# In-projection in 64 units under the arrival of x, with in_w read once, in an eight-core state-space and feed-forward layer

**Profile.** One profiled execution on the slowest core, in us unless ns is written; L12 is line 12 of the kernel. 1 busy time (PEld: TensorE's weight loads), 2 busy tenths in 40 slices (PEclk: granted clock), 3 DMA queues, 4 the chain that ended last, 5 costly groups with the idle time before them and its releaser, 6 DMA issues.

```text
span 2852.8 us, 32104 instructions; the slowest of 8 cores (2843.9 to 2852.8 us)
## 1 busy us (share of the span) xinstructions
PE 2650.5 (93%) x13336; PEld 1232.9 (43%) x13336; DVE 715.0 (25%) x855; ACT 446.0 (16%) x521; POOL 169.1 (6%) x316
## 2 busy tenths in 40 slices
PE   1159898999999999999999999999999999999999
PEld 1134344444444444444444444444444444444454
DVE  3342113444354660130130030031031031022023
ACT  4462113343111321001101100100100100100100
POOL 1000010000000000000000000000000000000000
PEclk9979999999999999999999999999999999999999
DMA  7623342222322122311321321321221221321388
GB/s 176 143 67 67 59 80 50 42 42 44 91 40 45 19 48 37 52 30 30 56 34 30 52 38 23 56 41 23 52 41 19 52 45 23 52 41 19 60 230 278
DMA packets 63836, 173.11 MB, mean 61 GB/s; under 512 B 9936, under 2 KB 16080, under 8 KB 61136
## 3 DMA queue, kind: packets, MB, share of 16 engines
q0 software_dynamic: 46112, 112.25, 24.0%
q1 hardware_dynamic: 17584, 58.81, 6.3%
HBM read 262.30 MB, written 20.97 MB: 99 GB/s over the span
## 4 chain that ended last, share of the span: by engine, by line
PE 91%; DMA 4%; ACT 3%; issue 2%; DVE 1%; SPq 0%; DVEq 0%; ACTq 0%; POOLq 0%
PE pt_b L889 15%; PE pt_a L889 15%; PE pt_a L907 14%; PE pt_b L907 14%; PE pt_a L658 4%; PE pt_a L826 4%; PE pt_b L826 4%; PE pt_b L658 4%; PE pt_b L810 3%; DMA pool<-x 3%; PE pt_a L849 2%; PE pt_b L936 2%; PE pt_a L936 2%; PE pt_b L849 2%; PE pt_a L775 1%
## 5 line engine op out<-in xcount | busy, mean ns | idle before, releaser
L889 PE MATMUL pt_a<-bufB,pool 128*128 128x512 bf16 x2048 | 447.2, 379 | 0.0
L889 PE MATMUL pt_b<-bufB,pool 128*128 128x512 bf16 x2048 | 447.2, 379 | 0.0
L907 PE MATMUL pt_a<-pool 128*128 128x512 bf16 x1792 | 395.9, 379 | 0.0
L907 PE MATMUL pt_b<-pool 128*128 128x512 bf16 x1792 | 395.9, 379 | 0.0
L1128 DVE TENSOR_TENSOR bufA<-pt_a,bufA 128x2048 bf16<-128x2048 f32 x48 | 110.0, 2292 | 885.2 <-PE pt_a L907 885.2
L889 PEld LDWEIGHTS pt_b<-bufB,pool 128*128 128x128 bf16 x2048 | 200.7, 98 | 241.3
L889 PEld LDWEIGHTS pt_a<-bufB,pool 128*128 128x128 bf16 x2048 | 200.1, 98 | 241.9
L907 PEld LDWEIGHTS pt_b<-pool 128*128 128x128 bf16 x1792 | 175.5, 98 | 211.3
L907 PEld LDWEIGHTS pt_a<-pool 128*128 128x128 bf16 x1792 | 175.2, 98 | 211.6
L1245 ACT ACTIVATE pool<-pt_a,b_c 128x2048 bf16<-128x2048 f32 x32 | 63.0, 1968 | 1140.9 <-PE pt_a L889 1140.8
L1128 DVE TENSOR_TENSOR bufA<-pt_b,bufA 128x2048 bf16<-128x2048 f32 x48 | 110.0, 2292 | 220.8 <-PE pt_b L907 220.8
(11 more groups left out here) (180 smaller groups left out, 1853.7 us busy)
## 6 DMA issues: line engine op xcount, KB each, us to landing
pool<-w_p POOLq DMA_DIRECT2D x64, 512.0 KB, 5.1
pool<-w_p POOLq DMA_DIRECT2D x112, 256.0 KB, 4.1
pool<-in_w_p POOLq DMA_DIRECT2D x48, 512.0 KB, 6.3
pool<-x SPq DMA_DIRECT2D x8, 2048.0 KB, 13.2
bufB<-x SPq DMA_DIRECT2D x32, 512.0 KB, 18.6
out<-bufB SPq DMA_DIRECT2D x32, 512.0 KB, 17.2
pool<-out_w_p POOLq DMA_DIRECT2D x16, 512.0 KB, 5.1
pool<-wa_p POOLq DMA_DIRECT2D x16, 256.0 KB, 5.5
```

Of the source, the lines that this page charges most:

```text
L889: i = e.matmul(pt[mh % 2][:, g * SEG:(g + 1) * SEG], w1sl(mh)[:, k * 128:(k + 1) * 128], B(k, g * SEG, (g + 1) * SEG), start=(k == 0), sto ...
L907: i = e.matmul(pt[m % 2][:, g * SEG:(g + 1) * SEG], w2ring(n)[:, k * 128:(k + 1) * 128], pool2[:, k * D + g * SEG:k * D + (g + 1) * SEG], ...
```

**Starting point.**

| | before |
|---|---|
| profiled execution | 2,854.34 us |
| span, slowest core of 8 | 2,852.8 us (2,843.9 to 2,852.8) |
| TensorE busy | 2,650.5 us, 93% |
| VectorE, ScalarE, GpSimd busy | 715.0, 446.0, 169.1 us |
| granted clock, mean of each core | 0.989 or 0.990 |
| HBM read, written | 262.30 MB, 20.97 MB |
| line 658, in-projection, 1,024 matmuls of 128x512 | 121.6 + 116.9 us busy |
| line 627, 256 transposes of 128x128 | 33.0 us busy |

**Task.**

```python
# per core: x is [2048 tokens, 2048] in f32; 16 heads of 128; hidden 8192; 8 experts of rank 128, top 2
xn = layernorm(x)                       # eps 1e-5, no weights
h = layernorm(xn, ln1_w, ln1_b)         # a layernorm of a layernorm
u = h @ in_w + in_b                     # the in-projection, 2048 x 2048
y = ssm_heads(u, A, Bm, Cm, Dm)         # a scan over the tokens, one state of 128 per head
x2 = xn + y @ out_w + out_b             # xn is the residual
m = gelu(layernorm(x2, ln2_w, ln2_b) @ w1 + b1) @ w2 + b2
# expert branch
logits = xn / max(norm(xn), 1e-12) @ router_w            # 8 of them
c = top-2 of softmax(logits), scaled to sum 1
e = sum_e c[e] * (xn @ Wa[e] @ Wb[e])
out = x + (x2 + m) + e
```

**Modification.** The x tiles are loaded one by one. Each block of in_w is read once, into one of two raw slots; from there TensorE takes its bias sum, and VectorE writes it, scaled, into one of eight places. The product is made of 64 units, one block of in_w by one group of 512 tokens, each with one PSUM bank in a ring of four; the first 32 (blocks 0 to 7) can start as soon as their group of x is transposed. Sums and squares become bn_stats and bn_aggr, on VectorE alone. Transposes are evacuated in two halves of eight blocks, one by ScalarE and one by VectorE. The router's arithmetic runs on four tiles at a time. The tiles are normalized with the factor of both LayerNorms at once; the second factor is taken out again for the experts' weights (a ninth column beside the eight) and for the residual, which is multiplied by a broadcast row in the out-projection stage. The order of the steps comes from a list simulation with fixed durations. The diff, cut to its core:

```diff
+        if t >= 4:
+            dep[("xload", t)].append(("norm", t - 4))
+        add(("st", t), "v", 2.8, [("xload", t)], 1)
+        add(("ln", t), "a", 0.5, [("st", t)])
+        add(("nb", t), "v", 0.2, [("ln", t)])
+        add(("norm", t), "a", 2.3, [("nb", t)])
+        add(("tr", t), "p", 1.0, [("norm", t)])
+        add(("trv", t), "v", 1.3, [("tr", t)])
+        add(("tra", t), "a", 1.2, [("tr", t)])
+        add(("rtm", t), "p", 1.0, [("trv", t), ("tra", t)], 2)
+    for g in range(4):
+        add(("rta", g), "a", 1.0, [("st", 4 * g + 3)], 2)
+        add(("rt", g), "v", 2.2, [("rtm", 4 * g + 3), ("rta", g)], 2)
     for m in range(NT):
-        out.append(("mm", m, 0, 0))
-        some()
-        if m + 1 < NT:
-            out.append(("prep", m + 1, 0))
-        out.append(("mm", m, 0, 1))
-        some()
-        if m + 3 < NT:
-            out.append(("load", m + 3, 0))
-        out.append(("uev", m, 0))
-        some()
-    for s in late:
-        out += [("p0", t, stage) for t, stage in steps[s]]
-    out += [("load", 0, 1), ("load", 1, 1), ("load", 2, 1), ("prep", 0, 1)]
-    for m in range(NT):
-        out.append(("mm", m, 1, 0))
-        if m + 1 < NT:
-            out.append(("prep", m + 1, 1))
-        out.append(("mm", m, 1, 1))
-        if m + 3 < NT:
-            out.append(("load", m + 3, 1))
-        out.append(("uev", m, 1))
+        if m >= 2:
+            dep[("wload", m)] += [("prep", m - 2), ("pre", m - 2)]
+        add(("prep", m), "v", 1.3, [("wload", m)] + ([("unit", m - 8, 3)] if m >= 8 else []))
+        add(("pre", m), "p", 1.0, [("wload", m)], 1)
+        add(("ub", m), "v", 0.1, [("pre", m)])
+        for g in range(4):
+            add(("unit", m, g), "p", 3.5,
+                [("prep", m), ("trv", 4 * g + 3), ("tra", 4 * g + 3)], 10 + 20 * g + m)
+            add(("uev", m, g), "a", 0.8, [("unit", m, g), ("ub", m)], 3)
+    for m in range(8, NT):
+        for g in range(4):
+            rank[("unit", m, g)] = 100 + 4 * m + g
+    free = {"dma": 2.0, "p": 0.0, "v": 4.0, "a": 0.0}
+    ready, end, out = {}, {}, []
+    todo = dict.fromkeys(dur)
+    while todo:
+        best = None
+        for st in todo:
+            if all(d in end for d in dep[st]):
+                at = max([free[eng[st]]] + [end[d] + 0.1 for d in dep[st]])
+                key = (at, rank[st])
+                if best is None or key < best[0]:
+                    best = (key, st)
+        (at, _), st = best
+        end[st] = free[eng[st]] = at + dur[st]
+        out.append(st)
+        del todo[st]
     return out
 
 
...
+
+    def trps(b):
+        return pt[1][:, b * 512:(b + 1) * 512].bitcast(BF16)
...
+    def ups(n):
+        return pt[0][:, (n % 4) * 512:(n % 4 + 1) * 512]
+
+    ln1w_full = bufB[:, 15 * D:16 * D]
+    is2_bc = pool1[:, 16384:18432]
+
+    def rawsl(m):
+        return pool1[:, 16384 + (m % 2) * 2048:18432 + (m % 2) * 2048]
+
+    def wsl(m):
+        return pool1[:, (m % 8) * 2048:(m % 8) * 2048 + 2048]
 
     def insl(m):
-        return pool1[:, (m % 3) * 2048:(m % 3) * 2048 + 2048]
-
-    def in_count(m, half):
-        n3 = len(range(m % 3, NT, 3))
-        return 16 * (half * n3 + m // 3 + 1)
+        return pool1[:, (m % 2) * 2048:(m % 2) * 2048 + 2048]
+
...
         for st in HEAD:
-            if st[0] == "p0" and st[2] == 0 and st[1] % 2 == 0:
+            if st[0] == "xload":
                 t = st[1]
                 if t >= 4:
-                    e.wait_ge(s["v_sum"], t - 2)
...
+                    e.wait_ge(s["v_st"], 5 * (t - 3))
+                    e.wait_ge(s["a_norm"], t - 3)
+                e.dma_start(out=xtile(t), in_=d_x[t * 128:(t + 1) * 128, :]).then_inc(
+                    s[f"xld{t % 4}"], 16)
...
         for st in HEAD:
...
+            if st[0] == "wload":
+                m = st[1]
+                if m >= 2:
+                    e.wait_ge(s["v_pr"], m - 1)
+                    e.wait_ge(s["p_pre"], m - 1)
+                if m < 8:
+                    t = min(m + 1, 15)
+                    e.wait_ge(s[f"xld{t % 4}"], 16 * (t // 4 + 1))
+                e.dma_start(out=rawsl(m), in_=d_inw[m].rearrange("p k j -> p (k j)")).then_inc(
+                    s[f"wld{m % 2}"], 16)
 
         def load_wa(n):
             if n == 0:
+                e.wait_ge(s["p_u"], 56)
                 e.wait_ge(s["p_pre"], NT)
+                e.wait_ge(s["v_pr"], NT)
...
         for st in HEAD:
-            if st[0] == "p0" and st[2] == 6:
+            if st[0] == "tr":
...
+                e.wait_ge(s["a_norm"], t + 1)
+                for b in range(2):
...
+                        e.wait_ge(s["v_tr" if b else "a_tr"], t)
+                    for kk in range(8):
+                        k = b * 8 + kk
+                        i = e.transpose(trps(b)[:, kk * 128:(kk + 1) * 128],
                                         xntile(t)[:, k * 128:(k + 1) * 128], ident_b[:, :])
                     i.then_inc(s["p_tr"], 1)
...
+            elif st[0] == "rtm":
+                t = st[1]
+                e.wait_ge(s["a_tr"], t + 1)
...
+                for k in range(NT):
+                    i = e.matmul(rtps(t), A(k, t * 128, t * 128 + 128),
+                                 rwb[:, k * 8:(k + 1) * 8], start=(k == 0), stop=(k == NT - 1))
+                i.then_inc(s["p_rt"], 1)
...
-            elif st[0] == "mm":
-                m, half, kh = st[1:]
-                q = half * NT + m
-                if kh == 0:
-                    e.wait_ge(s["v_pr"], q + 1)
-                    if m == 0:
...
-                        e.wait_ge(s["a_u"], q - 1)
-                for k in range(kh * 8, kh * 8 + 8):
-                    for gg in range(2):
-                        g = half * 2 + gg
-                        i = e.matmul(pt[m % 2][:, gg * 512:(gg + 1) * 512],
-                                     insl(m)[:, k * 128:(k + 1) * 128],
-                                     A(k, g * SEG, (g + 1) * SEG),
-                                     start=(k == 0), stop=(k == NT - 1))
-                if kh == 1:
-                    i.then_inc(s["p_u"], 1)
+            elif st[0] == "unit":
+                m, g = st[1:]
+                e.wait_ge(s["v_pr"], m + 1)
+                e.wait_ge(s["a_tr"], 4 * (g + 1))
+                e.wait_ge(s["v_tr"], 4 * (g + 1))
+                if n_u >= 4:
+                    e.wait_ge(s["a_u"], n_u - 3)
+                for k in range(NT):
+                    i = e.matmul(ups(n_u), wsl(m)[:, k * 128:(k + 1) * 128],
+                                 A(k, g * SEG, (g + 1) * SEG),
+                                 start=(k == 0), stop=(k == NT - 1))
+                i.then_inc(s["p_u"], 1)
+                n_u += 1
...
                 if l == 0:
                     e.wait_ge(s[f"mt{i % 2}"], 32 * (i // 2 + 1))
                     if i == 0:
-                        e.wait_ge(s["a_tr"], 64)
+                        e.wait_ge(s["a_u"], 64)
...
                 elif n >= 2:
                     e.wait_ge(s["v_wa"], n - 1)
-                e.matmul(waps(g), sel8[0:8, e_ * 128:(e_ + 1) * 128],
-                         cb8[0:8, g * SEG:(g + 1) * SEG], start=True, stop=True
+                e.matmul(waps(g), sel9[0:9, e_ * 128:(e_ + 1) * 128],
+                         cb9[0:9, g * SEG:(g + 1) * SEG], start=True, stop=True
                          ).then_inc(s["p_cb"], 1)
             elif st[0] == "wam":
                 n, k2 = st[1:]
...
+                    e.wait_ge(s["a_is2"], g - 1)
+                e.matmul(waps(g), sel9[0:9, 1024:1152], cb9[0:9, g * SEG:(g + 1) * SEG],
+                         start=True, stop=True).then_inc(s["p_is2"], 1)
 
         for m in range(NT):
             if m == 0:
                 e.wait_ge(s["v_y"], 32)
                 e.wait_ge(s["a_y"], 32)
             if m == 1:
-                e.wait_ge(s["v_wa"], 32)
...
+            if st[0] == "st":
+                t = st[1]
+                e.wait_ge(s[f"xld{t % 4}"], 16 * (t // 4 + 1))
+                if t >= 2:
+                    e.wait_ge(s["v_st"], 5 * (t - 1))
+                c = (t % 2) * 24
+                for j in range(4):
+                    e.bn_stats(stats[:, c + 6 * j:c + 6 * j + 6], seg(xtile(t), j)
+                               ).then_inc(s["v_st"], 1)
+                e.wait_ge(s["v_st"], 5 * t + 4)
+                e.bn_aggr(mv[:, 2 * t:2 * t + 2], stats[:, c:c + 24]).then_inc(s["v_st"], 1)
...
+            elif st[0] == "trv":
+                t = st[1]
+                e.wait_ge(s["p_tr"], 2 * t + 2)
+                outap = bass.AP(bufA, 8 * D + t * 128, [[NT * D, 128], [D, 8], [1, 128]])
+                e.tensor_copy(outap, trps(1)).then_inc(s["v_tr"], 1)
...
+                e.tensor_sub(cc[:, :], cc[:, :], lnv4).then_inc(s["v_rt"], 1)
+                e.tensor_sub(l1_c[:, :], l1_c[:, :], lnv4).then_inc(s["v_rt"], 1)
+                e.wait_ge(s["p_rt"], 4 * g + 4)
+                e.wait_ge(s["a_rt"], 5 * g + 4)
```

(169 more changed lines are left out.)

294 lines of the change are left out of this document (95 added, 199 removed).

**Outcome.** Run time went down by 4.7%.

The changed kernel takes 2,720.3 us against 2,854.3 us before (medians of three runs each): 134 us less, ratio 0.9527 with a 95% interval of 0.9506 to 0.9549. The forecast was 2,736 us, with 2,712 to 2,764 as its range. All times and ratios leave out runs in which a die ran slower at a lower granted clock: here one of four of each kernel (2,757.0 and 3,158.9 us), and in the experiments a few more, so that of the old kernel with two edits only one run of four is left.

A forecast was written before the change was run, and what follows sets the result against it. The feed, then TensorE, bounds the head: 114 us of loads, 8 of last-tile work, 180 of units, 8 of small matmuls, 15 for the clock, so 325 against 443 us, 118 less: 2,736 us, range 2,712 to 2,764.

The forecast's parts named there:

- The hidden product: In-projection: units of 16 matmuls (3.46 us each) move under the loads; 12 units done by the time x is transposed.
- the gap for weights read again: Middle of the in-projection: a wait of 6.15 us for weights read a second time, scaling of 1.2 us behind it, removed.
- 20 MB as written at 184 GB/s: Head: 16 MB of x and half of in_w (4 MB) must land by the last x tile, 109 us.
- they cost what the sums did: Head: the new LayerNorm statistics cost the same as the old sums.
- The forecast time of the feed: Head: the loads up to the last x tile take 109 us, say 114 us with the start.
- 8 us for the last tile's statistics, norm and transposes: Head, behind the feed: statistics, norm and transpose add 8 us.
- 52 units in 180 us: In-projection after x is transposed: 12 units are done, 52 are left on TensorE, 180 us.
- 8 us of small matmuls: Head, beside the remaining units: bias sums and router take some 8 us.
- 15 us for a dip of the clock: Head: 15 us added for a dip like the granted clock's fall to 0.61 when TensorE first became busy.
- Four small matmuls and their copies: Added work for the second LayerNorm's factor: four small matmuls and copies add 1 to 2 us.
- The 16 multiplies of 1.22 us: Residual: the second LayerNorm's factor costs 16 VectorE multiplies of 1.22 us, in a stage where VectorE is half idle.
- The way to the slow side: Head: late loads, TensorE behind transposes, no unit hidden, clock 0.61; head ends at 484 us, kernel 2,895 us; slower 0.03.

**Why the prediction was right, and where its sum was off.**

**The direction and the range were right; the time was forecast 16 us too long.** The forecast was that x would come through LayerNorm and transposes earlier, and that part of the product would run under it, so that the head (all up to the end of the in-projection) would end at 325 us instead of 443 us. It ended at 304 us, 21 us sooner than forecast, and the stage behind it gave 5.6 us back that the forecast did not subtract.

**The main cause of the gain is the earlier x.** The last transpose of x starts at 124.9 us instead of 221.9 us: 97.0 of the 139.4 us by which the head got shorter. With all 64 units of the in-projection (16 matmuls each) held back behind the last transposes, the kernel still took 2,769.8 us and kept two thirds of its gain of 134 us. The hidden product is the second part: 224 instead of 64 matmuls stand before the last transposes, 34.5 us. The other 7.9 us are about the gap for weights read again, which is gone.

**What brings x early is three things, and the forecast named only one.** It counted megabytes: 20 MB as written at 184 GB/s, 109 us. It named no order of steps, and of the statistics it said that they cost what the sums did, so it put the squares taken off ScalarE at nothing. Runs showed that bytes are one limit of three:

- The old order. ScalarE's list had the norm of a pair behind the squares of the next pair, and the load of the pair after that waited for the norm. With this order alone changed in the old kernel, it took 2,825.4 us, 32 us less: 14 us from earlier transposes and about 14 us from 64 more matmuls ahead of them.
- The early reads. The old kernel read all 16 MB of in_w beside the first tiles of x, and twice again for the product. With 14 of these 16 blocks not read, and the old order, it took 2,829.7 us, 25 us less. With both, 2,792.3 us in one run, 63 us less, and the last transposes came 52 us earlier, where the two alone gave 14 and 24 us. In the changed kernel 8 MB more reads beside x cost about 18 us.
- ScalarE's work. With one pass of squares over each tile put back into the changed kernel it took 2,742.7 us, 22 us more, and the last transposes came 22 us later. That is what it is worth to have the squares off ScalarE, as far as a kernel shows it whose order was computed without them.

So 52 us (order and reads) and 22 us (squares) of the 97.0 us have a run behind them. Adding them up is an estimate, as they were measured in two different kernels, and the cut of the reads went further than the change, which still loads ten blocks of in_w in its first 110 us. The other 23 us were not taken apart. One candidate is that two engines evacuate the transposes instead of one, which takes ScalarE from 36.7 to 16.2 us of such copies; others are tiles loaded one by one, and units of 16 matmuls instead of 32 between them. No run here separates these.

**The forecast time of the feed was right by luck, with wrong terms.** It let the feed land by 114 us and added 8 us for the last tile's statistics, norm and transposes: 122 us, and they ended at 125.1 us. (The bytes are 20.97 MB, which at its rate gives 114 us before any start.) But the loads ran faster than the 184 GB/s that it used (246 and 263 GB/s in the first 40 us). The last load of x was issued at 97.4 us, and the DMA engines' busy share fell from 0.71 in 102:103 to 0.08 in 103:104 and 0.00 in the next. So the feed took about 103 us, and what followed took 22 us instead of 8. ScalarE was busy 15.48 of 20 us in 100:120, VectorE did router arithmetic from 105.3 us and came to the last tile's statistics at 110.5 us, and with its norm done at 119.4 us the last tile waited until 124.0 us for TensorE to finish a unit of 6.02 us.

**The terms of the sum that were mis-sized.** The forecast had 122 us, 52 units in 180 us, 8 us of small matmuls and 15 us for a dip of the clock. Measured from the end of the last transposes: 50 units, 172.8 us, and 6.1 us for all else, the clock among it. The units counted were two short (7 us). The largest miss, 17 us, is in the last two terms, 23 us against 6.1. The 15 us for the clock were added to the stretch in which TensorE sets the pace, but the granted clock was 0.82 to 0.91 in 60:120, while x was still arriving, and behind the last transposes it was below 1.00 in only one window of 20 us (0.92). Ahead of the last transposes the 14 units took 58.2 us of TensorE instead of 48.4, yet with all units held back the transposes ended only 4.4 us earlier. So most of the dip fell where it cost little.

**What was added was under-priced in one place.** Four small matmuls and their copies were put at 1 to 2 us. They stand at the end of the state-space stage and wait twice for another engine (0.79 and 0.62 us), and the matmuls behind them ran slower (0.63 us instead of 0.38 us each, at a granted clock of 0.77): the stage grew from 281.9 to 287.5 us. Without the broadcast and the residual's multiplies the stage was 282.4 us and these matmuls took 0.38 us. The 16 multiplies of 1.22 us were forecast to be hidden, and were: everything from the out-projection on took 2,128.1 us with them, 2,128.5 us without and 2,127.6 us before.

**The way to the slow side did not come.** It was that with a fixed order, computed with 4 us per load, TensorE would stand behind late transposes with no unit hidden, at a granted clock of 0.61. Loads came nearly as computed: the steps of the list put the end of the last load of x at 100 us, and it landed at about 103 us; 14 units were done before the last transposes. Of the trap a small part came: the last tile waited 4.7 us behind a unit.

**What to carry to other kernels.**

When a tuned kernel waits for its input, look for the order in which each engine takes its queue before counting bytes: a wait for a load can be caused by a step that only stands too late in another engine's list. Limits in series hide each other, so one part alone may show a small gain and both a larger one; test them in pairs. Put the price of a slow clock on stretches that the engine bounds, and price small broadcasts at the end of a stage by their round trips, not by their busy time.

**What the runs showed of the hardware.**

**Clock.** In the changed kernel the granted clock fell to 0.82 to 0.91 while units of the product alternated with waits. With the units held back, TensorE was busy 42.55 of 120.7 us, then went straight into 233.8 us of product, and the column read 1.00 in both. Yet the transposes in that sparse stretch ran at little more than half speed: the first row is from the timeline of the kernel with the units held back, the second from that of the changed kernel, where a unit ran just before.

```profile
60.39 1.86 PE L628 MATMUL pt_b<-ident_b,bufB 128*128 128x128 bf16 x16 [4.41 <-ACT bufB L1192]
```

```profile
46.20 1.06 PE L628 MATMUL pt_b<-ident_b,bufB 128*128 128x128 bf16 x16
```

So a 1.00 beside a mostly idle TensorE does not say that its few instructions ran at 2.4 GHz. The Trainium skill, "TensorE: Matmul & The Clock Gate", Part 1, says that "the default state is throttled, and activity releases the throttle"; the 1.86 against 1.06 us agree with it.

**Copies from PSUM.** The same half of a tile's transposes, 128x1024 bf16, took VectorE 667 ns and ScalarE 1,014 ns, in the groups of the changed kernel:

```profile
L1198 ACT ACTIVATE bufA<-pt_b 128x1024 bf16<-128x1024 bf16 x16 | 16.2, 1014 | 5.4 <-PE pt_b L628 5.1 <-issue 0.2
L979 DVE COPY bufA<-pt_b 128x1024 bf16<-128x1024 bf16 x16 | 10.7, 667 | 19.2 <-PE pt_b L628 19.2
```

The Trainium skill, "VectorE: DVE Perf Modes", in its section on the perf-mode tier table, lets a copy from PSUM run at up to twice the base rate; by the cycle table of its section on the TRN2 errata, with that factor, 120 + 512 cycles at 0.96 GHz give an estimate of 658 ns, and the 667 ns agree.

**Statistics.** One bn_stats over 128x512 f32 took 680 ns and bn_aggr 264 ns. Four bn_stats in a row take 2.47 us in the timeline, so a tile costs VectorE 2.47 + 0.26 = 2.7 us, against 2.29 us for the old sum. ScalarE's squares, 1.9 us for each tile in the kernel before, are gone:

```profile
L1148 ACT ACTIVATE bufB<-pool 128x2048 bf16<-128x2048 f32 x16 | 30.4, 1902 | 49.0 <-DMA pool<-x 49.0
```
